# Keys, values and expert layer of a fused Perceiver block: other operand types, other tiles, another order

## What was changed

- Context, key weights and value weights are each split in two float32r parts (upper, rest); keys and values become three float32r products (upper by upper, upper by rest twice) where one f32 product stood. ScalarE makes the upper part of the context, GpSimd its rest (four instructions a tile), VectorE the parts of the weights once.
- The masked copies of q (cross and self attention) are one VectorE instruction each that reads PSUM, where four read an SBUF copy; ScalarE's copy of the self attention's q goes.
- The expert layer runs in two parts of four tiles. Part A stands among the last turns, part B behind them. f1 has 32 moving columns (64 before); f2 holds the activations as stationary operand (64x32 tiles) and moves the f2 weights, 256 columns wide; VectorE's transposition replaces the TensorE transpositions; the product back to rows has a larger stationary operand prepared by GpSimd.
- The order is new on every engine: the first two turns and the last five are written out, products on tiles of the same shape stand together, and `ROOM` is new. Three dummy products (`kept_warm`) are added. f2's last 20 of 32 blocks are loaded once the cross attention is done.

```diff
+            def ctx_lower():
+                for c in range(DC):
+                    for b in range(RB):
+                        s = slice(b * SC, b * SC + SC)
+                        last = g.tensor_tensor(ctx_lo[:, c, s], ctx_s[:, c, s], ctx_hi[:, c, s].bitcast(F32), ALU.subtract)
+                last.then_inc(S["k_ctx_lo"], 1)
...
+            def choice_spread(n):
+                shape = [P, 2, TG, GT]
+                for odd in range(2):
+                    keep = cst[:, C_GPAR + 2 * odd * TG:C_GPAR + (2 * odd + 2) * TG].rearrange("p (v g) -> p v g", v=2)
+                    last = g.tensor_tensor(perm_spread[n][:, 2 * odd:2 * odd + 2, :, :],
+                                           perm_m[:, n, :].rearrange("p (g t) -> p g t", g=TG).unsqueeze(1).broadcast_to(shape),
+                                           keep.unsqueeze(3).broadcast_to(shape), ALU.mult)
+                last.then_inc(S["e_px"], 1)
...
+            def ctx_upper():
+                a.copy(ctx_hi[:, :, :], ctx_s).then_inc(S["k_ctx_hi"], 1)
...
+            def queries_rest():
+                v.tensor_tensor(q_rest, one_bank("queries")[:, 0:D].rearrange("p (c b t) -> p c b t", c=DC, b=RB),
+                                q_up.bitcast(F32), ALU.subtract).then_inc(S["k_qrest"], 1)
...
             def queries_masked():
-                for j in range(REP):
-                    last = v.tensor_scalar(q_hi[:, :, :, j, :], q_up.bitcast(F32), cst[:, C_ROW4 + j:C_ROW4 + j + 1], None,
-                                           ALU.mult)
-                last.then_inc(S["k_qhi"], 1)
+                shape = [P, DC * RB, REP, T]
+                v.tensor_tensor(q_hi[:, :, :, :, :].rearrange("p c b j t -> p (c b) j t"),
+                                one_bank("queries")[:, 0:D].rearrange("p (u t) -> p u t", t=T).unsqueeze(2).broadcast_to(shape),
+                                cst[:, C_ROW4:C_ROW4 + REP].unsqueeze(1).unsqueeze(3).broadcast_to(shape),
+                                ALU.mult).then_inc(S["k_qhi"], 1)
...
             def q_masked(l):
-                for j in range(REP):
-                    last = v.tensor_scalar(q_bd[l][:, :, :, j, :], q_t[l][:, :, :, :], cst[:, C_ROW4 + j:C_ROW4 + j + 1], None,
-                                           ALU.mult)
-                last.then_inc(S[f"s_qbd{l}"], 1)
+                shape = [P, DC * RB, REP, T]
+                v.tensor_tensor(q_bd[l][:, :, :, :, :].rearrange("p c b j t -> p (c b) j t"),
+                                one_bank(f"q_t{l}")[:, 0:D].rearrange("p (u t) -> p u t", t=T).unsqueeze(2).broadcast_to(shape),
+                                cst[:, C_ROW4:C_ROW4 + REP].unsqueeze(1).unsqueeze(3).broadcast_to(shape),
...
+            def inner_biased(part, j):
+                src = one_bank(f"f1{'AB'[part]}{j}")[:, 0:8 * 32].rearrange("p (r h g) -> p r h g", r=4, h=2)
+                bias = fb[:, :].rearrange("p (r j h) -> p r j h", r=4, j=4)[:, :, j, :]
+                v.tensor_tensor(inner[part][:, j, :, :, :], src, bias.unsqueeze(3).broadcast_to([P, 4, 2, 32]), ALU.add).then_inc(S["e_bi"], 1)
+
+            def slots_out_v(j):
+                v.tensor_copy(slot_out[0][:, 4 * j + 2:4 * j + 4, :].rearrange("p h d -> p (h d)"), two_banks(f"f2A{j}")[:, 1, :]).then_inc(S["e_cp_v"], 1)
+
+            def slots_to_rows(part, x):
+
+                to = slot_out[part][:, :, 64 * x:64 * x + 64].rearrange("p m (d e) -> p d m e", e=2)
+                if part == 0:
+                    src = slot_out[0][:, :, 64 * x:64 * x + 64].rearrange("p m (d e) -> p d e m", e=2)
+                else:
+                    src = bank[:, :, :].rearrange("p k (h d) -> p (k h) d", h=2)[:, :, 64 * x:64 * x + 64].rearrange(
+                        "p m (d e) -> p d e m", e=2)
+                v.transpose(to, src).then_inc(S["e_t"], 1)
+
+            def combined(n):
+                xs = x_all[:, n, :].rearrange("p (d e) -> p d e", e=2)
+                v.tensor_tensor(xs, one_bank(f"out{n}")[:, 0:D].rearrange("p (e d) -> p d e", e=2), xs, ALU.add).then_inc(S["e_y"], 1)
...
+            def kept_warm(room, n):
+
+                for _ in range(n):
+                    mm(one_bank(room), ident_h, mask_h, start=True, stop=True)
...
             def keys(m):
+
                 for c in range(DC):
-                    last = mm(one_bank(f"keys{m}"), xk_w[:, c, m * P:m * P + P], ctx_s[:, c, :],
-                              start=(c == 0), stop=(c == DC - 1))
+                    for w, s in ((xk_hi, ctx_hi), (xk_lo, ctx_hi), (xk_hi, ctx_lo)):
+                        last = mm(one_bank(f"keys{m}"), w[:, c, m * P:m * P + P], s[:, c, :],
+                                  start=(c == 0 and w is xk_hi and s is ctx_hi), stop=(c == DC - 1 and s is ctx_lo))
                 last.then_inc(S["k_key_mm"], 1)
 
             def values(b):
+
                 for s in range(SCC):
                     o = b * SC + s * P
                     for c in range(DC):
-                        last = mm(one_bank(f"values{b}")[:, s * D:s * D + D], ctx_s[:, c, o:o + P], xv_w[:, c, :],
-                                  start=(c == 0), stop=(c == DC - 1))
-                last.then_inc(S["k_val_mm"], 1)
+                        for x_part, w in ((ctx_hi, xv_hi), (ctx_hi, xv_lo), (ctx_lo, xv_hi)):
+                            last = mm(one_bank(f"values{b}")[:, s * D:s * D + D], x_part[:, c, o:o + P], w[:, c, :],
+                                      start=(c == 0 and x_part is ctx_hi and w is xv_hi), stop=(c == DC - 1 and x_part is ctx_lo))
+                last.then_inc(S[f"k_val_mm{b}"], 1)
...
+            def expand(part, j):
+
+                dst = one_bank(f"f1{'AB'[part]}{j}")
+                for r in range(4):
+                    for h in range(2):
+                        for c in range(DC):
+                            for a in range(2):
+                                slot, at = 16 * r + 4 * j + 2 * h + a, 16 * r + 4 * j + 2 * a + h
+                                last = mm(dst[a * FF:a * FF + FF, (2 * r + h) * 32:(2 * r + h) * 32 + 32],
+                                          f1_w[:, c, slot * FF:slot * FF + FF], sel_t[part][:, c, at, :],
+                                          start=(c == 0), stop=(c == DC - 1))
+                last.then_inc(S["e_f1_mm"], 1)
+
+            def contract(part, j):
+
+                dst = two_banks(f"f2{'AB'[part]}{j}")
+                for h in range(2):
+                    for r in range(4):
+                        for a in range(2):
+                            last = mm(dst[32 * r:32 * r + 32, a, h * D:h * D + D], inner[part][a * FF:a * FF + FF, j, r, h, :],
+                                      f2_w[a * FF:a * FF + FF, 8 * r + 2 * j + h, :], start=True, stop=True)
+                last.then_inc(S["e_f2_mm"], 1)
+
+            def scatter(n):
+
+                rows = slot_out[n // 4][:, :, :].rearrange("p m (d e) -> p m e d", e=2)
+                for e in range(2):
+                    for odd in range(2):
+                        for j in range(4):
+                            g = n % 4 * TG + 2 * j + odd
+                            last = mm(one_bank(f"out{n}")[32 * j:32 * j + 32, e * P:e * P + P],
+                                      perm_spread[n][:, 2 * odd + e, 2 * j:2 * j + 2, :].rearrange("p g t -> p (g t)"),
+                                      rows[:, g // 2, g % 2, :], start=(odd == 0), stop=(odd == 1))
+                last.then_inc(S["e_sc_mm"], 1)
...
+                cross_values(3, True)
+                cross_values(3, False)
+                pe.wait_ge(S["w_f"], 48)
+                pe.wait_ge(S["s_sel"], 8)
+                expand(0, 0)
+                pe.wait_ge(S["s_xfT"], 5)
+                logits()
+                pe.wait_ge(S["s_qk1"], 11)
+                turn_q(1)
+                turn_q(0)
+                pe.wait_ge(S["s_qk0"], 14)
+                turn_k(0)
+                turn_k(1)
...
+                pe.wait_ge(S["s_sel"], 13)
+                kept_warm("sel0", 2)
+                pe.wait_ge(S["s_pbd"], 8)
+                pe.wait_ge(S["s_xflo"], 8)
+                select(0)
+                pe.wait_ge(S["s_sel"], 14)
+                select(1)
+                pe.wait_ge(S["s_sel"], 16)
+                expand(1, 0)
+                expand(1, 1)
+                pe.wait_ge(S["e_re"], 5)
+                contract(1, 0)
+                expand(1, 2)
+                pe.wait_ge(S["e_re"], 6)
+                contract(1, 1)
+                expand(1, 3)
+                pe.wait_ge(S["e_re"], 7)
+                contract(1, 2)
+                pe.wait_ge(S["e_re"], 8)
+                contract(1, 3)
+                pe.wait_ge(S["e_px"], 6)
+                pe.wait_ge(S["e_t"], 8)
+                scatter(5)
+                scatter(4)
+                pe.wait_ge(S["e_px"], 7)
+                scatter(6)
+                pe.wait_ge(S["e_px"], 8)
+                scatter(7)
...
```

(186 more changed lines are left out.)

1685 lines of the change are left out of this document (1223 added, 462 removed), and 12 rows, old and new, of the table ROOM.

## The program it belongs to

```python
# differential cross attention to the context: 16 sub-heads of 16, values centred per head afterwards
q, k, v = layernorm(x) @ Wq.T, ctx @ Wk.T, ctx @ Wv.T
attn_w = softmax(q k / 4)                       # [b, 16, 64, 256]
attn = (attn_w[even] - lambda_full * attn_w[odd]) @ v
x = x + (layernorm_per_head(attn) * 0.64) @ Wo.T
# two causal self attention layers: rms norm, rope, norm of q and k, 16 heads of 16 on 4 key heads
# expert choice, groups of 16 rows, 16 experts of 4 slots, width 64
logits = einsum('...btd,des->...btes', grouped, controller)
perm = (logits + tie == max over rows)
sel = einsum('...btd,...btes->...besd', grouped, perm)
inner = relu(einsum('...besd,desf->...besf', sel, f1) + bias)
# inner goes through f2 and back to the rows by perm
```

## Baseline

| | before |
|---|---|
| median of 3 runs | 352.5 us |
| the profiled execution | 352.69 us |
| its span in the profile | 350.9 us |
| TensorE matmul busy | 320.0 us (91%) |
| TensorE weight load busy | 234.9 us (67%) |
| VectorE busy | 225.2 us (64%) |
| ScalarE busy | 182.6 us (52%) |
| GpSimd busy | 66.2 us (19%) |
| chain that ended last: PE / DVE / ACT | 82% / 10% / 5% |
| granted TensorE clock over the span | 0.961 of full speed |

### Its profile

The page is one execution under the profiler, slowest core; times in us unless marked ns, Lnnn a source line. Parts: engine busy times, 40 slices in busy tenths (PEclk is TensorE's granted clock), DMA queues, the critical chain, the costliest instruction groups (busy, mean ns, idle before and its releaser), DMA issues.

```text
span 350.9 us, 9304 instructions
## 1 busy us (share of the span) xinstructions
PE 320.0 (91%) x3940; PEld 234.9 (67%) x3940; DVE 225.2 (64%) x542; ACT 182.6 (52%) x450; POOL 66.2 (19%) x108
## 2 busy tenths in 40 slices
PE   1989899999999999999999999999995968579986
PEld 0576676776687677767766676676772745359984
DVE  1954955858585677667676668667666844224766
ACT  2334374476438544954585458446666452214762
POOL 1302211320231223212221312131113020000000
PEclk9999999999999999999999999999999995559999
DMA  7949079010010002000100010000000000000003
GB/s 227 328 150 395 7 243 299 2 62 2 2 62 4 2 0 62 3 2 2 60 3 4 0 62 3 2 0 3 2 2 0 2 2 0 1 2 5 2 2 120
DMA packets 14313, 18.65 MB, mean 53 GB/s; under 512 B 1088, under 2 KB 13888, under 8 KB 14016
## 3 DMA queue, kind: packets, MB, share of 16 engines
q1 hardware_dynamic: 14272, 18.06, 15.4%
HBM read 17.01 MB, written 1.05 MB: 51 GB/s over the span
## 4 chain that ended last, share of the span: by engine, by line
PE 82%; DVE 10%; ACT 5%; DMA 1%; issue 1%; SPq 1%; DVEq 0%
PE bank L976 12%; PE bank L1050 10%; PE bank L1035 7%; PE bank L990 6%; PE bank L982 6%; PE bank L970 5%; PE bank L1096 5%; PE bank L1321 4%; PE bank L1085 4%; PE bank L1122 3%; PE bank L1028 3%; PE bank L1011 3%; PE bank L1307 3%; PE bank L1000 2%; PE bank L1334 2%; DVE nmax L708 2%
## 5 line engine op out<-in xcount | busy, mean ns | idle before, releaser
L708 DVE TENSOR_REDUCE nmax<-bank 128x4 f32<-128x1024 f32 x32 | 38.2, 1219 | 13.1 <-PE bank L1011 13.0
L337 POOL TENSOR_TENSOR rot_s<-raw,cst 128x160 f32<-128x160 f32 x32 | 20.9, 673 | 71.8 <-ACT raw L444 71.8
L990 PE MATMUL bank<-xv_w,ctx_s 128*128 128x256 f32 x128 | 30.6, 382 | 1.0 <-DVE qkv_w L670 1.0
L982 PE MATMUL bank<-ctx_s,xk_w 128*128 128x512 f32 x64 | 31.2, 616 | 0.0
L990 PEld LDWEIGHTS bank<-xv_w,ctx_s 128*128 128x128 f32 x128 | 23.6, 190 | 4.2 <-DVE qkv_w L670 1.2
L976 PE MATMUL bank<-qkv_w,hn_t 128*128 128x384 f32 x64 | 24.6, 507 | 0.9 <-ACT hn_t L429 0.9
L462 ACT ACTIVATE probs<-bank 128x1024 f32<-128x1024 f32 x16 | 16.3, 1016 | 17.0 <-PE bank L1085 16.9
L771 DVE TENSOR_SCALAR q_bd<-q_t,cst 128x256 f32<-128x256 f32 x64 | 21.0, 398 | 5.8 <-ACT q_t L456 5.8
L465 ACT COPY hn_t<-bank 128x256 f32<-128x256 f32 x16 | 5.9, 373 | 34.8 <-PE bank L1103 34.8
L1096 PEld LDWEIGHTS bank<-v_bd,probs 128*64 128x64 f32 x512 | 16.9, 143 | 7.5 <-issue 3.8
L1035 PE MATMUL bank<-q_hi,k_hi 64*128 64x256 f32 x128 | 20.7, 319 | 0.0
(11 more groups left out here) (143 smaller groups left out, 740.6 us busy)
## 6 DMA issues: line engine op xcount, KB each, us to landing
ctx_s<-in_ctx_t SPq DMA_DIRECT2D x16, 256.0 KB, 2.9
f_room<-in_f SPq DMA_DIRECT2D x1, 4096.0 KB, 14.5
f_w<-in_f SPq DMA_DIRECT2D x1, 4096.0 KB, 18.3
out<-x_all SPq DMA_DIRECT2D x8, 128.0 KB, 1.9
x_all<-in_x SPq DMA_DIRECT2D x1, 896.0 KB, 8.8
csth<-in_const_h SPq DMA_DIRECT2D x1, 672.0 KB, 6.5
sel_room<-in_lqkv SPq DMA_DIRECT2D x1, 384.0 KB, 6.5
xk_w<-in_xk SPq DMA_DIRECT2D x1, 256.0 KB, 2.8
```

The lines of the kernel that those rows point to most:

```text
L337: last = g.tensor_tensor(rot_s[l][:, :, to], src[:, :, fr], sin, ALU.mult)
L708: v.tensor_reduce(nmax[:, 4 * i:4 * i + 4], two_banks(f"max{i}").rearrange("p v (a s) -> p (v a) s", a=2), AX, ALU.max, negate=True).then_ ...
L982: last = mm(one_bank(f"keys{m}"), xk_w[:, c, m * P:m * P + P], ctx_s[:, c, :], start=(c == 0), stop=(c == DC - 1))
L990: last = mm(one_bank(f"values{b}")[:, s * D:s * D + D], ctx_s[:, c, o:o + P], xv_w[:, c, :], start=(c == 0), stop=(c == DC - 1))
```

## A guess before measuring

The prediction took TensorE to bound the kernel: 352.5 - 9 (keys and values) - 8 (order) - 16 (expert layer) - 5 (drain) = 314.5 us, stated as 314. Range 299 to 330 us.

## Timing with the edit

The kernel now needs 9.1% less time.

The changed kernel takes 320.44 us (median of 4 runs, 319.94 to 321.61) against 352.0 us (median of 4 runs, 350.67 to 355.43): a ratio of 0.9095 with a 95% interval of 0.9023 to 0.9166, 32 us less. The profiled execution took 320.89 us, its span is 319.0 us.

The account below looks back on a forecast made before the run.

Parts of the forecast that it names:

- the fourth: In the drain, part A fills TensorE's idle time and a fuller drain keeps the clock up: perhaps 5 us gained.
- Keys and values, 9 us forecast: Key and value products on TensorE: float32r parts take 5.8 us against 7.5; 1.2 us a tile, about 9 us in all.
- Order, 8 us forecast: TensorE's turns: about ten fewer tile-shape changes a turn at 0.1 us each, 1 us a turn, 8 us in all.
- Expert layer behind the last turn, 16 us forecast: After the last turn only part B remains: f1 about 7, f2 4, transpositions 5, rest unchanged; 16 of 32 us saved.
- Drain, 5 us gain forecast: Part A's 15 us of TensorE work fills drain idle time; a steadier clock about pays the excess, perhaps 5 us gained.
- The case for slower: GpSimd and ScalarE exposed before keys in eight turns, drain stretched 15 us by part A: 363 us; slower 0.04.

## Afterwards

### Why the prediction was right, and which steps missed

The prediction was 314 us with a range of 299 to 330; measured were 320.44. Faster, and within the range; three of its four gains were mis-sized and the fourth had the wrong sign. That the sum comes so near is in part luck: over the seven turns the order gained 8 us more than forecast and the drain fell 7 us short, 4 us of each being work that moved from the one to the other.

Places are told by a mark: on TensorE one product a tile turns the maxima of the scores, so two of them are one turn apart. The drain is what lies between the eighth of them and the last selection product.

**Main cause.** 23.4 of the 32 us come in the seven turns between the first and the eighth turning of the maxima (about 4 of them because work moved behind the eighth), where TensorE is busy nearly always: a full turn went from 34.26 to 30.79 us. Of these 3.47 us, 1.23 are the float32r parts (with keys and values in f32 again a full turn takes 32.02 us, the kernel 326.98), and 2.24 come with the new order, which has 13 changes of tile shape in a full turn where the old one had 30. The full turn of the old order and the one of the new order with f32 keys and values have the same 412 records of the same forms, and TensorE never waits in either, so the new masks of q, or shorter waits, can't be in the 2.24 us. The records just ahead of a change of shape account for 2.37 us, and the rest of the turn for -0.13. That such a change costs time by itself is also shown by adding some: six equal products a turn between the groups of cross-value products, 11 more changes, made the kernel 9.1 us slower than the same six in one row (335.26 against 326.14 us), and six interruptions of the same tile shape did not (326.59 us). The other 13.1 us are gained behind the last selection, in the expert layer, of which half now stands in the drain; 4.7 us are lost at the start (2.4) and in the drain (2.3). Of the start, 0.6 to 1.1 us is scatter, as runs with the same instructions there have it at 22.83 to 23.31 us against 23.89; the cause of the rest is open.

**Keys and values, 9 us forecast.** With keys and values in f32 again the kernel took 6.5 us more. The price of a product was right (0.24 us forecast, 0.23 measured, weight loads hidden), and so was the 1.2 us a full turn (1.23 measured); the step that missed is taking it eight times. The seven turns gained 7.0 us: 1.23 in a middle turn, but 0.6 in the second and 0.3 in the last, and the first tile's keys stand ahead of the first turning, where nothing was gained beyond scatter. Three products take 0.69 us (3 x 0.23) where one f32 product of 512 columns takes 0.86, a fifth less. The Trainium skill (FP8 and Floating Point Precision, TensorE Precision Notes) has true FP32 as four passes through the array; the traces agree roughly, 0.86 us for an f32 product of 512 columns against 0.23 us for a float32r one.

**Order, 8 us forecast.** The step was ten changes of tile shape fewer a turn at 0.1 us each, and both sizes were too low: the records show 17 fewer, at 0.14 us by the records of the full turn and 0.16 us by the added products. 2.24 us a full turn were measured against 1 forecast, and 16.4 us over the seven turns (217.33 - 200.88 with f32 keys and values), some 12 to 13 of them for equal work. I had read the lost overlap only at the end of a group; a product that stands alone between two groups loses at both ends. The Trainium skill (TensorEngine Tiling (Array Packing), Key Properties) says that changing the tiling mode, and not merely the tile, drains TensorE; the traces agree, with 0.16 us for a change of shape and none for a change of tile.

**Expert layer behind the last turn, 16 us forecast.** 13.1 us measured. f1 of part B (7 forecast, 7.9 measured), f2 (4, and 4.2) and the transpositions (5, and 4.7) came close: 16.8 us stay of 32. The step that failed is that the rest stays as it was: from the end of the transpositions to the end of the span it was 6.7 us and is now 9.1. The products back to the rows were 64 records of 256 columns for all eight tiles and are 128 of 128 columns for the four of part B (each still with a stationary operand of 128x32). They take 5.5 us on the chain, because none starts before all four transpositions are done. And the clock is low there: while VectorE transposes, TensorE has no product for 4.9 us, and then its granted clock is 0.54 from 310.0 to 313.7 us, with starts 49 ns apart against 28 ns once it is back at full. All six edited kernels show the same pause, and a clock of 0.56 to 0.70 over these products. At 28 ns all 128 would take 3.6 us, so some 1.9 us of the 5.5 are the clock (an estimate from these distances). Before, TensorE did the transpositions itself and the clock was 1.00 there.

**Drain, 5 us gain forecast.** It got 2.3 us longer; for equal work, without the 4 us that moved behind the eighth turning, about 2 us shorter. That part A would fit in nearly free was right: cut to almost nothing, 17 us of TensorE work less, it shortens the drain by 2.35 us (the total was 317.7 us). That the clock stays up was right too: 1.00 with part A, 0.74 to 0.88 in the later stretches without, 0.5 before. What failed is the net of the two, a clock that pays for part A and leaves 5 us over. The last f32 projection of queries, keys and values comes 9 us later behind the eighth turning than before (53.7 us against 44.8): 4.0 are part A's, about 4 the moved work. From there to the last selection it was 27.1 us at a clock of 0.58 and is 20.6 us at 1.00, and 22.2 us without part A at 0.77. So the leg is shorter where the clock is higher, but 27.1 and 20.6 differ in the order too, and the clock's share was not tested apart.

**The case for slower** (GpSimd and ScalarE exposed ahead of the keys, 363 us) didn't come: GpSimd's four subtractions take 0.75 us each, 2.9 us a tile, and TensorE is busy 39.99 of the 40 us from 100 to 140 us, so nothing of it is exposed there. VectorE's sum did not change (225.2 and 225.8 us): the masks of q take 29.2 us where they took 37.8 (durations added up), and the eight transpositions, 12.7 us, are new.

### What to carry to other kernels

Where TensorE has no idle time, its time is still not fixed: count the changes of tile shape in its order, price one from the start-to-start times at the end of a group (0.14 to 0.16 us here), and put products of one shape in one row. Work of a last stage that can be done for the first tiles belongs in the drain of the pipeline, where 17 us of TensorE work cost 2.35 us: they filled 4.5 us of idle time, and the clock was 1.00 with them and 0.91 without. When estimating a last stage that moves to smaller pieces, look at what its last step must wait for: a step that overlapped may then stand alone on the chain, and behind a pause of TensorE it may run at half the clock (here 4.9 us of pause, then 0.54). And when you read a gain between two marks, check that both orders have the same work between them.

### What was unexpected of the hardware

- A change of tile shape costs 0.16 us, eleven of them 1.80 us a turn; four narrow f32 products on four 128x32 tiles in the middle of such groups add only their own 0.22 us.
- f1's records cost nearly the same with half the moving columns: 256 records of 64 columns took 9.0 us, 256 of 32 columns 7.9 us. Dividing the expert layer in two parts so makes f1 1.8 times as expensive (16.4 us of busy time), which only the drain hides.
- f2 with the activations stationary (64x32 tiles, 256 columns) took 4.2 us for half the groups; with the weights stationary (64x128 tiles, 64 columns) it took 14.5 us for all, at 57 ns a record.
- VectorE's transposition of 128x1024 f32 depends on its source: 1.21 us from PSUM, 1.96 us within SBUF, both in 32x32 blocks with a stride of two.
